# Two score products moved between value projections, bank waits split up, a bias addition moved into the fourth quad

### What does this kernel compute?

```python
q = (x1 @ wq.T).reshape(b, n, HEADS, HEAD_DIM).transpose(0, 2, 1, 3)
k = (x2 @ wk.T).reshape(b, m, HEADS, HEAD_DIM).transpose(0, 2, 1, 3)
v = (x2 @ wv.T).reshape(b, m, HEADS, HEAD_DIM).transpose(0, 2, 1, 3)
attn = softmax(q @ k.T * SCALE)              # x1 = layernorm(x), x2 = ctx_1024
x = x + tanh(g_xattn[1]) * ((attn @ v) @ wo.T + bo)
```

### What does the change do?

Three things are moved. The scores of heads 0 and 1 are issued behind the first and the second of the last three early pieces (values of batch 3), not behind all of them. The waits for the read-out of the last four early pieces are split: ahead of the scores of head 2 only the piece in bank 7 is waited for, and the pieces of the other three banks behind the scores of heads 2 to 7. The scaling of the output bias and its addition to x leave the place ahead of the first row maximum and are issued in quad 3, behind the row maxima of quad 5. No work is added or taken away.

```diff
+BIAS_AT = 3
+SCORES_AFTER = {len(EARLY) - 3: [0], len(EARLY) - 2: [1]}
...
-            dve.wait_ge(s("ld_wb"), 64)
-            link(nc.vector.tensor_scalar(grow[:], brow["bo"][0:T], tg[0:T, 1:2], None, ALU.mult))
-            link(nc.vector.tensor_tensor(x[:], x[:], grow[:].unsqueeze(1).to_broadcast([T, NB, D]), ALU.add))
+
+            def add_output_bias():
+                dve.wait_ge(s("ld_wb"), 64)
+                link(nc.vector.tensor_scalar(grow[:], brow["bo"][0:T], tg[0:T, 1:2], None, ALU.mult))
+                link(nc.vector.tensor_tensor(x[:], x[:], grow[:].unsqueeze(1).to_broadcast([T, NB, D]), ALU.add))
...
                 if t + AHEAD < NQUAD:
                     row_max(t + AHEAD, range(2, 4))
+                if t == BIAS_AT:
+                    add_output_bias()
                 if b >= 1 and g == 1:
                     c_normalise(b - 1)
...
                     early(n)
+                    for m in SCORES_AFTER.get(n, ()):
+                        scores(m)
                     n += 1
...
             pe.wait_ge(s("c_vones"), 2)
-            for piece in EARLY[-len(KV_BANKS):]:
-                pe.wait_ge(s(read_out(piece)[0]), read_out(piece)[1])
             pe.wait_ge(s("q_low"), 2 * KT)
+            early_read(len(EARLY) - 3)
...
-            for n in range(4 * AHEAD):
+            for n in range(2, 4 * AHEAD):
                 scores(n)
+            for m in (len(EARLY) - 4, len(EARLY) - 2, len(EARLY) - 1):
+                early_read(m)
             for t in range(NQUAD):
```

More of the change, by code:

```diff
@@ L1992, in _ @@
                         last.then_inc(s("o_pe"), 1)
[L1994 to L2005, removed]
-            for piece in EARLY[-len(KV_BANKS):]:
-                pe.wait_ge(s(read_out(piece)[0]), read_out(piece)[1])
-            pe.wait_ge(s("q_low"), 2 * KT)
             def scores(n):
@@ L2019, in scores, with early_read @@
                    True, True).then_inc(s("c_s"), 1)
+            n = len(FIRST)
+            for half in range(3):
+                for _ in BEFORE[half][n if half == 0 else 0:]:
+                    if half and EARLY[n] == BEFORE[half][BETWEEN]:
+                        c_queries(half - 1)
+                    if EARLY[n] == KS[BACK[1][0]][0]:
+                        pe.wait_ge(s("ld_ctx1"), 48)
+                    early(n)
+                    for m in SCORES_AFTER.get(n, ()):
+                        scores(m)
+                    n += 1
+                if half < 2:
+                    ln_pe("c", range(NB // 4 * half, NB // 4 * (half + 1)))
+            def early_read(n):
+                pe.wait_ge(s(read_out(EARLY[n])[0]), read_out(EARLY[n])[1])
+            pe.wait_ge(s("c_vones"), 2)
+            pe.wait_ge(s("q_low"), 2 * KT)
+            early_read(len(EARLY) - 3)
             def self_scores(n):
```

### What did one profiled run look like?

One profiled execution on the slowest core, in us unless ns is written; L12 is line 12 of the kernel. 1 busy time (PEld: TensorE's weight loads), 2 busy tenths in 40 slices (PEclk: granted clock), 3 DMA queues, 4 the chain that ended last, 5 costly groups with the idle time before them and its releaser, 6 DMA issues.

```text
span 510.5 us, 9060 instructions
## 1 busy us (share of the span) xinstructions
PE 477.6 (94%) x3274; PEld 322.0 (63%) x3274; DVE 263.6 (52%) x656; ACT 193.4 (38%) x483; POOL 146.6 (29%) x177
## 2 busy tenths in 40 slices
PE   8999898999999989999999998799899899999991
PEld 7477654445557668888888876677667574444440
DVE  4746552122134686566669886786642226124351
ACT  2333131111113445555565666889841122100000
POOL 2320114010117125423336333330010775002142
PEclk9999889999999989999999999999998999999997
DMA  7999904579974686974623544368440254011100
GB/s 243 418 316 417 401 32 117 185 301 381 406 272 132 207 251 197 278 242 153 202 93 123 163 133 118 131 195 288 148 191 0 79 163 121 1 56 37 30 17 20
DMA packets 33829, 92.61 MB, mean 181 GB/s; under 512 B 7949, under 2 KB 19149, under 8 KB 30584
## 3 DMA queue, kind: packets, MB, share of 16 engines
q1 hardware_dynamic: 27576, 79.82, 45.4%
q0 software_dynamic: 5776, 12.13, 7.7%
q10 hardware_dynamic: 432, 0.07, 0.1%
HBM read 73.91 MB, written 18.43 MB: 181 GB/s over the span
## 4 chain that ended last, share of the span: by engine, by line
PE 77%; DVE 10%; issue 4%; ACT 3%; DMA 2%; POOL 2%; POOLq 0%; SPq 0%; DVEq 0%; ACTq 0%
PE pb L1634 71%; DVE nmx L1440 1%; POOL xs_dram L679 1%; DVE prob L1447 1%; PE pb L1849 1%; DVE nmx L1384 1%; DMA hN<-yt_dram 1%; PE pb L1644 1%; DVE hN L1158 1%; DVE x L1327 1%; PE pb L1958 1%; PE pb L1813 1%; PE pb L2091 1%; DMA xs_dram<-arena,slot 1%; DVE ctxbuf L1400 1%
## 5 line engine op out<-in xcount | busy, mean ns | idle before, releaser
L1634 PE MATMUL pb<-split 128*100 128x362 f32 (+3 forms) x352 | 84.5, 323 | 2.5 <-DVE nmx L1384 1.6
L1634 PE MATMUL pb<-ring,big 128*116 (+1 forms) x232 | 76.8, 578 | 0.0
L1384 DVE TENSOR_REDUCE nmx<-pb 100x1 f32<-100x361 f32 x128 | 62.2, 526 | 24.1 <-PE pb L1634 22.6
L1634 PEld LDWEIGHTS pb<-split 128*100 128x100 f32 (+2 forms) x352 | 59.8, 179 | 10.9 <-DVE nmx L1384 4.4
L1634 PEld LDWEIGHTS pb<-ring,big 128*116 128x116 f32 (+1 forms) x232 | 31.2, 162 | 42.0 <-issue 40.9
L1022 ACT ACTIVATE big<-pb 121x400 f32<-121x400 f32 (+1 forms) x96 | 48.2, 505 | 18.7 <-PE pb L1634 16.0
L740 POOL TENSOR_TENSOR shift<-consts,nmx 100x400 fp32r<-100x400 f32 x32 | 28.3, 885 | 70.5 <-DVE nmx L1384 67.3
L1634 PE MATMUL pb<-hT,wgu 128*128 128x400 f32 (+1 forms) x112 | 36.4, 464 | 3.2 <-ACT tT L955 1.3
L1634 PE MATMUL pb<-shift 100*121 100x400 f32 (+1 forms) x96 | 34.7, 361 | 0.0
L659 POOL TENSOR_TENSOR rstd<-std,minus_half 100x2 f32<-100x2 f32 (+2 forms) x13 | 11.8, 905 | 69.8 <-DVE std L1476 36.8
L1634 PE MATMUL pb<-wdn,big 128*100 128x256 f32 x128 | 29.2, 380 | 1.3 <-DVE big L1513 1.3
(11 more groups left out here) (277 smaller groups left out, 839.1 us busy)
## 6 DMA issues: line engine op xcount, KB each, us to landing
ring<-in_e_gate_up SPq DMA_DIRECT2D x12, 1024.0 KB, 9.8
split<-kx_dram SPq DMA_DIRECT2D x16, 724.0 KB, 5.1
ring<-in_e_down SPq DMA_DIRECT2D x12, 512.0 KB, 6.8
kx_dram<-split POOLq DMA_DIRECT2D x16, 362.0 KB, 4.5
ctxbuf<-in_e_gate_up SPq DMA_DIRECT2D x4, 1024.0 KB, 13.1
ring<-in_w_experts SPq DMA_DIRECT2D x4, 1024.0 KB, 8.3
ctxbuf<-in_ctxT SPq DMA_DIRECT2D x5, 726.0 KB, 11.3
split<-qx_dram SPq DMA_DIRECT2D x32, 100.0 KB, 2.5
```

The costliest lines, as they stand in the source:

```text
L1384: nc.vector.tensor_reduce(nmx[:, t % 4, q:q + 1], PB[SB[n % 3]][0:T, 0:CTX], AX.X, ALU.max, negate=True) \
L1634: return nc.tensor.matmul(o, l, r, start=start, stop=stop)
```

### How long did it take before?

| | |
|---|---|
| time, median of 3 runs | 510.98 us (508.09 to 512.56) |
| time of the profiled execution | 512.28 us |
| its span | 510.5 us |
| PE busy | 477.6 us, 94% of the span |
| DVE busy | 263.6 us, 52% |
| ACT busy | 193.4 us, 38% |
| POOL busy | 146.6 us, 29% |
| chain that ended last | PE 77%, DVE 10%, issue 4%, ACT 3%, DMA 2%, POOL 2% |

### Faster or slower?

Run time went up by 1.2%.

The kernel after takes 515.07 us (median; 513.92 to 517.62), the kernel before 509.69 us over all its runs beside it (508.09 to 512.56). The ratio is 1.0118, with a 95% interval of 1.0085 to 1.0152: slower by 5.4 us, where a time of 511.2 us had been forecast. The profiled execution after took 515.0 us, with a span of 512.8 us; TensorE is busy for 475.6 us of it, 2 us less than before: what was added is time in which TensorE stands still.

What follows compares the result with a forecast made beforehand. TensorE's in-order stream was taken as the bound; -1.1 to -1.8 us at the start and a +1.5 us stall nearly cancel, giving 511.2 us, 8 times in 10 between 508.6 and 513.3 (within 1%: 0.93).

Steps and rivals of the forecast that it cites:

- A gain of 1.1 us at the start, perhaps 0.7 more by the clock: First scores: head 2's maximum starts at 184.1, not 185.2 us; a denser TensorE stream may keep the clock up.
- A stall of about 1.5 us: Quad 3: the moved bias delays head 24's row maximum to 203.8 us; head 27's scores, reached near 202.4, wait.
- The clock: Strongest way to slower: the new 1.5 us stall lowers TensorE's clock, costing another 1.7 us, for about 513.1 us.
- The cancellation: Whole kernel: -1.1 to -1.8 us at the start and +1.5 at the stall nearly cancel, 0.1 off to 0.4 on.

### Why the prediction missed

The kernel became slower because the bias, moved between the row maxima of quad 5 and quad 6, makes TensorE stand still and then run at half clock, while the time won at the start is lost again in a wait for transfers. In the profiled executions the transposes of batch 0, counted from the query projections, moved from 29.14 to 32.87 us, by 3.7 us: -0.15 from the start of the attention, about +2.3 from the bias's wait, about +1.6 from the clock. With the bias moved alone the kernel took 514.29 us beside 509.9, 4.4 us more, against 5.4 for the whole change.

- **A gain of 1.1 us at the start, perhaps 0.7 more by the clock.** The earlier start came as told, and was even larger than forecast: the first row maximum came at 181.71 instead of 184.28 us, and quad 2's product with its maxima 2.2 us earlier. The step that failed is that it would last: measured to the scores of head 16, the gain was 0.15 us. These scores are the next product in TensorE's stream and the first of batch 1. They need that batch's queries, whose last load landed at 191.85 us before and at 192.34 after. Before, TensorE got there at 192.24 and did not wait, so the chain of waits showed TensorE alone; after, it was there at 190.28 and stood for 2.15 us, until 0.09 us behind the landing. No more than 0.4 us could be won there with the load landing when it did, and the chain before could not name a wait that was met with so little to spare. These are the views of that load, first before and then after: line, names, the issue's length in ns and its start in us, then the time from issue to landing.

```profile
L534 SPq DMA_DIRECT2D split<-qx_dram x1: 593/593/593, 187.4 to 187.4; - x1
DMA to landing us min/median/max: 4.5/4.5/4.5
```

```profile
L536 SPq DMA_DIRECT2D split<-qx_dram x1: 593/593/593, 186.9 to 186.9; - x1
DMA to landing us min/median/max: 5.5/5.5/5.5
```

  The load was issued 0.5 us earlier after the change and took 1.0 us longer. The DMA queues show what else moved. Windows from 190 to 192 us, first before and then after; columns are packets, MB and share of the 16 engines. The hardware queue carries the loads of batch 1, the software queue the keys of a later batch that GpSimd stores:

```profile
q0 software_dynamic: 165, 0.61, 81.4%
q1 hardware_dynamic: 47, 0.09, 13.2%
```

```profile
q0 software_dynamic: 129, 0.44, 62.6%
q1 hardware_dynamic: 77, 0.15, 29.0%
```

  Loads of batch 1 still move at 190 us in both, with the engines nearly full. Earlier row maxima also let GpSimd issue its store of keys earlier (187.38, not 188.77 us), and its packets then mix with those loads from 189 us, not from 190. Loading the queries some 2.5 us earlier left the wait where it was (2.77 us idle in a kernel without the bias): that load then took 8.1 us to land. So the issue is not the limit. That the other transfers of the stretch are is argued from the full engines; no run took them, or the store of keys, away. As for the clock, it was 1.00 from 186.0 to 189.4 us where it had been 0.51, but it was 1.00 there too with the bias moved alone, behind the same 0.89 us stand as before: that the denser stream kept it up is not shown.

- **"A stall of about 1.5 us" at the scores of head 27.** This was the stop ahead of the last score product of quad 6, which waits for the maximum behind the moved bias. The place, the head and the cause were right; the size was short. The addition took 2.82 us there, not the 2.29 us of its old place, and TensorE stood for 1.94 us. With matmuls of no use filling the standstills, so that the clock stayed at 1.00, the stretch from head 16 to the transposes took 17.50 us instead of 15.22: the bias costs 2.3 us by itself. The addition ran beside GpSimd's product of maxima (201.04 to 201.93 us) after the move, and beside none before. The Trainium skill, in "SBUF — State Buffer", section "SBUF: two separate sides", says that VectorE and GpSimd take turns on a shared pair of ports when a VectorE operation has two inputs in SBUF, as this addition does, and the GpSimd operation reads SBUF. The 0.53 us by which the addition grew agree with that, though no run took GpSimd's work away.

- **The clock.** The forecast named it as the strongest way to be slower, at 513.1 us, and gave the middle to a case without it. It came: 0.57 for 3.8 us behind the 1.94 us stand, and 19.10 us from head 16 to the transposes against 17.50 with TensorE kept busy, so 1.6 us, near the 1.7 that the forecast gave for it. The same price shows without any filler: from the scores behind the stand to the transposes it is 6.82 us in the complete kernel, and 5.18 with half of the bias, where the clock stayed at 1.00. "TensorE: Matmul & The Clock Gate" of the Trainium skill, in its part on the clock gate, calls the throttled state the default and says that activity releases it. The traces agree at this place, with 1.00 where matmuls of no use ran through the wait and 0.57 where it was empty.

- **The cancellation.** The forecast set a gain of 1.1 to 1.8 us against a stall of 1.5. It failed for want of the gain: -0.15 in place of -1.1 to -1.8, then +2.3 and +1.6. (Its own terms give 0.3 us off to 0.4 on, not 0.1 off; that slip decides nothing here.) The parts also don't simply add. With the bias left out altogether, and nothing to wait for at head 27, the kernel still took 513.57 us: it arrived at head 16 early, stood for 3.10 us, and there the clock fell to 0.50, so 15.22 us became 17.67. With that stand filled, 15.31. Being early for data that are not there was itself a cost.

The traces account for 3.7 to 4.1 us (the shift at the transposes, and the same with 0.34 us from before the attention), the medians differ by 5.4 (interval 4.3 to 7.7 us). The clocks of the other executions tell more. The mean granted clock was 0.984 over the six executions of the complete kernel and 0.990 over 50 of the kernel before, and among these 50 each thousandth of clock goes with some 0.6 us (508.1 us at 0.993 and above, 511.9 at 0.988 and below). By that estimate some 3.5 of the 5.4 us go with the clock and some 2 are left for the wait on the bias, near the 2.3 us of the traces. The same working leaves 1.7 of 4.4 us with the bias moved alone (clock 0.986) and 0.2 of 3.7 with the bias left out (0.984). With half of the bias the executions other than the profiled one had 0.980 to 0.987.

Open: in which places the executions without a trace lost the clock. Filling the standstills brought the clock of the complete kernel back to 0.989 on average, but its time only to 513.96 us (ratio 1.0086 beside 1.0118, with overlapping intervals); in its profiled execution the queries landed later, and what the fillers themselves cost was not separated. A kernel with the scores and waits moved and the bias in its old place was not tried; the one without the bias comes nearest.

### What carries over to other kernels?

A gain on the engine that the chain of waits shows as the only limit lasts only up to the next data that this engine needs: look for the next transfer, and compare its landing with the time at which the engine now gets there (here 0.4 us were to spare, and 2.2 had been won). A block of work of 2 to 3 us on a helper engine belongs where nothing behind it is awaited within that time; in its old place the bias was over at 183.97 us, before the first maximum could start at 184.28, and so cost little. Count a standstill of TensorE as its length plus what the matmuls behind it may lose at half clock, here 1.6 us behind 1.94.

### What was not expected of the hardware?

- Standstills of like length had different ends: 2.15 us ahead of head 16 left the clock at 1.00 (whole change), 1.94 us ahead of head 27 brought 0.57, and 3.10 us ahead of head 16 brought 0.50 (bias left out). The same 0.89 us ahead of the first scores was followed by 0.51 from 186.0 to 189.4 us in the kernel before and by 1.00 there with the bias moved alone. So the length of one gap alone did not decide it.
- Half clock was free in one place: before, TensorE ran at 0.51 from 186.0 to 189.4 us, and still got to head 16 0.4 us after its data were there; with that stretch at full clock after the change, the time was waited out at head 16 instead.
- Issuing a load 2.5 us earlier did not bring it: it landed after 8.1 us instead of 5.5, at 192.66 and 192.43 us.
